# Relative attention: group constants issued by GpSimd, the exponential table loaded behind the bias copies, first shift rows issued by ScalarE

## The edit

`constants` for buffers 1 and 2 moves from ScalarE to GpSimd: buffer 1 ahead of the bias additions, buffer 2 behind the first group's `left_values`. In ScalarE's program a `load_table` of `Exp` takes their place. `shift_rows` becomes a function of the issuing engine; SyncE keeps groups 1 to 3, and ScalarE issues those of group 0 at the end of step 8 (`JLAG - 2`), behind the band of tile 17.

```diff
+        def shift_rows(eng, n):
+            eng.wait_ge(s["shift_ev"], 2 * n + 2)
+            if n >= 3:
+                eng.wait_ge(s["ST"], PER * (n - 2))
+            for g in range(2):
+                for e in range(2):
+                    r = 64 * g + 54 + e
+                    eng.dma_start(Q[n % 3][r:r + 1, :, :].rearrange("r c t -> r (c t)"), mhl[:, n % 2, e, :]
+                                  ).then_inc(s[f"shift_in{n % 2}"], 16)
...
             for n in range(NGRP):
-                shift_rows(n)
+                if n >= 1:
+                    shift_rows(sp, n)
                 diagonals(n)
...
+            constants(pool, 1)
             bias.gpsimd(pool)
             pool.wait_ge(s["bp_in"], 16)
             nc.gpsimd.tensor_tensor(G.xo[:, :, :], G.xo[:, :, :], bp[:, :].unsqueeze(1).to_broadcast([P, NQT, D]),
                                     ALU.add).then_inc(s["bias"], 1)
             left_values(0)
+            constants(pool, 2)
             for g in range(NGRP * NQT):
                 store(g)
...
             bias.scalar(act)
-            constants(act, 1)
-            constants(act, 2)
+            load_table(nc, G, ACT.Exp)
...
                 band(2 * d)
                 probabilities(2 * (d - JLAG) + 1)
                 band(2 * d + 1)
+                if d == JLAG - 2:
+                    shift_rows(act, 0)
```

More of the change, by code:

```diff
@@ L2236, in load_keys @@
                                              [[32 * S, 2], [S, 4], [1, CW]])).then_inc(s[f"k_in{n % 3}"], 16)
[L2239 to L2247, removed]
             def load_bias(n):
```

## The program it belongs to

```python
q, k, v = (qkv[0] * scale, qkv[1], qkv[2])          # 16 heads of 16 features
attn = einsum('bhid,bhjd->bhij', q, k)
attn = attn + take_along_axis(einsum('bhid,hdm->bhim', q, rpe_k_table), idx)
attn = attn + swapaxes(take_along_axis(einsum('bhjd,hdm->bhjm', k * scale, rpe_q_table), idx), 2, 3)
attn = softmax(attn)
out = einsum('bhij,bhjd->bhid', attn, v)
out = out + einsum('inbh,hnd->bhid', segment_sum(attn by bucket), rpe_v_table)
x = x + (out @ w_proj.T + b_proj)
```

## The kernel as it stood

| | before |
|---|---|
| time, median of 3 runs | 477.56 us (475.71 to 490.78) |
| profiled execution, device time | 476.86 us |
| its span, slowest core (core 7) | 475.1 us |
| spans of the 8 cores | 471.8 to 475.1 us |
| busy in the span: TensorE, VectorE, ScalarE, GpSimd | 80%, 69%, 50%, 34% |
| attention loop on core 7, first to last maximum | 301.5 to 424.2 us |

### Profiler output for the unedited kernel

One profiled execution on the slowest core, in us unless ns is written; L12 is line 12 of the kernel. 1 busy time (PEld: TensorE's weight loads), 2 busy tenths in 40 slices (PEclk: granted clock), 3 DMA queues, 4 the chain that ended last, 5 costly groups with the idle time before them and its releaser, 6 DMA issues. The chain is left out here.

```text
span 475.1 us, 13545 instructions; the slowest of 8 cores (471.8 to 475.1 us)
## 1 busy us (share of the span) xinstructions
PE 382.1 (80%) x5587; PEld 243.9 (51%) x5587; DVE 329.6 (69%) x555; ACT 238.6 (50%) x368; POOL 160.0 (34%) x232
## 2 busy tenths in 40 slices
PE   1699398878999879836499999686599999999863
PEld 1365255443467636524466799353355554554442
DVE  3689776589656858988867678588368888861055
ACT  3687453202664268635231543244367776878722
POOL 3035184000000009910390568537054346432000
PEclk9989989879999979986699999889579999999985
DMA  7820039950300043000014336878751754312001
GB/s 202 240 93 1 1 46 124 133 56 1 90 4 4 0 111 85 1 0 1 2 51 148 105 92 139 174 195 219 163 142 70 184 164 110 97 68 46 3 0 46
DMA packets 51929, 40.53 MB, mean 85 GB/s; under 512 B 30006, under 2 KB 48284, under 8 KB 51804
## 3 DMA queue, kind: packets, MB, share of 16 engines
q1 hardware_dynamic: 50236, 33.10, 32.5%
q0 software_dynamic: 1280, 6.29, 3.5%
q10 hardware_dynamic: 352, 0.28, 0.2%
HBM read 21.42 MB, written 12.93 MB: 72 GB/s over the span
## 5 line engine op out<-in xcount | busy, mean ns | idle before, releaser
L2483 DVE TENSOR_REDUCE a1c_nm<-a1c_S 128x1 f32<-128x1024 f32 x58 | 68.8, 1218 | 21.5 <-PE a1c_S L2537 21.5
L2407 ACT ACTIVATE a1c_PT<-a1c_ST 128x1024 f32<-128x1024 f32 x51 | 52.2, 1024 | 13.7 <-PE a1c_ST L2537 13.7
L385 DVE TENSOR_TENSOR f_hlo<-f_h,f_hhi 128x512 f16<-128x512 f32 x32 | 30.5, 953 | 10.0 <-ACT f_hhi L249 9.8
L2425 ACT ACTIVATE a1c_Pb<-a1c_S,a1c_nm 128x192 f32<-128x192 f32 (+1 forms) x58 | 24.0, 416 | 23.4 <-DVE a1c_nm L2483 23.4
L1621 POOL TENSOR_SCALAR a1p_edged<-a1p_edged 128x256 f32<-128x256 f32 x1 | 1.3, 1303 | 99.9 <-DMA a1p_blk<-in_blk_dram 99.9
L2357 POOL TENSOR_TENSOR a1c_lt<-a1c_lt 128x256 f32<-128x256 f32 (+5 forms) x56 | 31.7, 566 | 4.4
L421 PE MATMUL f_psH<-f_xhi,sw1T 128*128 128x512 f16 x64 | 27.7, 433 | 4.3 <-DVE f_xlo L298 4.3
L440 PE MATMUL f_psY<-sw2T,f_hhi 128*128 128x256 f16 x112 | 26.8, 278 | 5.1 <-DVE f_hlo L385 5.1
L243 ACT ACTIVATE f_h<-f_psH,b,a 128x512 f32<-128x512 f32 x32 | 24.8, 776 | 11.7 <-PE f_psH L421 10.7
L2537 PE MATMUL a1c_ST<-a1c_Q,a1c_KR 56*128 56x512 f16 (+5 forms) x140 | 21.2, 309 | 10.7 <-DMA a1c_Q<-a1c_mhl 6.1
L2348 POOL DMA_DIRECT2D a_band<-a1c_Pb x16 | 9.1, 566 | 59.1 <-ACT a1c_Pb L2425 58.8
(11 more groups left out here) (390 smaller groups left out, 1051.2 us busy)
## 6 DMA issues: line engine op xcount, KB each, us to landing
a_band<-a1c_Pb POOLq DMA_DIRECT2D x16, 384.0 KB, 3.2
a_bias<-a1b_G SPq DMA_DIRECT2D x16, 192.0 KB, 3.8
a1c_Dt<-a_band SPq DMA_DIRECT2D x16, 126.0 KB, 2.9
a1c_Q<-a_qk SPq DMA_DIRECT2D x24, 64.0 KB
a1c_KL<-a_qk SPq DMA_DIRECT2D x24, 64.0 KB
a1c_KR<-a_qk SPq DMA_DIRECT2D x24, 64.0 KB
a1c_Gx<-a_bias SPq DMA_DIRECT2D x16, 96.0 KB, 3.2
a1c_Gx<-a_bias SPq DMA_DIRECT2D x16, 80.0 KB, 3.7
```

Source lines behind the costliest of these rows:

```text
L385: nc.vector.tensor_tensor(hlo[:, n % NB, :], h[:, n % NB, :], hhi[:, n % NB, :], ALU.subtract).then_inc(s["hlo"], 1)
L2407: nc.scalar.activation(PT[:, q % 8, :, :], place(q), ACT.Exp).then_inc(s["exp"], 1)
L2425: nc.scalar.activation(Pb[:, band_slot(t), w0:GW], own_scores(t)[:, I * P - 32 + w0:I * P - 32 + GW], ACT.Exp, bias=nm[:, n % 2, col:col + ...
L2483: nc.vector.tensor_reduce(nm[:, n % 2, col:col + 1], own_scores(t), AX.X, ALU.max, negate=True).then_inc(s["max"], 1)
```

## Forecast, written ahead of the run

The prediction took two TensorE waits in the attention stage as the bound. The first score by key 8.8 us sooner, less 0.5 for the low clock, gave 476.86 - 8.3 = 468.6, stated as 468.4 us, range 465.0 to 471.6.

## On the chip

The edit saved 1.5% of the run time.

| | before | after |
|---|---|---|
| time, median (4 runs each, side by side) | 477.39 us (475.71 to 490.78) | 470.38 us (470.06 to 470.76) |
| profiled execution | 476.86 us | 470.47 us |
| its span, slowest core | 475.1 us (core 7) | 468.6 us (core 4) |
| spans of the 8 cores | 471.8 to 475.1 us | 464.0 to 468.6 us |

The ratio is 0.985, with a 95% interval of 0.982 to 0.987: 7.0 us less, within the 2% band. Each ratio compares fast runs alone, as now and then any of these kernels falls into a slower state, here in the run of 490.78 us. The forecast was 468.4 us, the range 465.0 to 471.6.

What follows compares the result with a forecast made beforehand.

Steps and rivals of the forecast that it cites:

- both stalls: Attention stage: TensorE's waits of 4.2 us for ScalarE's first band and 6.1 us for the shift rows would go.
- GpSimd's second cover: GpSimd's eight pairs of bias additions: gaps of about 0.45 us would take up some 3.2 us of delay.
- the first cover: GpSimd's 4.81 us idle gap before its first bias addition would hold eight constant DMAs, 4.4 us.
- Gain at tile 16: VectorE's maximum of tile 16 would come 5.1 us earlier: 3.44 idleness, about 1.5 smaller gaps, 0.2 rate.
- the third part: ScalarE issuing group 0's shift rows: first score by key at 328.2, 8.8 us sooner, between 6.7 and 9.1.
- Price of ScalarE's issues: ScalarE's four shift-row DMAs behind band 17 would take 2.41 us together, between 2.1 and 3.8.
- The clock falls: TensorE's clock still falls on the slowest core: the 1.9 us stay, transposes and fills lose about 0.5.
- rival 3: GpSimd becomes the bound: at 2.5 us a DMA 12 us late, 480.5 us; decision point 2.0 us; chance 0.02.
- Rival 1: TensorE's clock stays up around the first score by key: gain 10.7 us, 466.2 us; chance 0.25.
- Rival 2: A transfer takes the wait's place, shift rows landing late or bias stores holding first exponential: 470.2 to 471.5 us; chance 0.19.
- the first part: Constants issued by GpSimd, taken with the early table load: tile 16 5.1 us earlier, attention start unmoved.
- Rivals 3 and 4: Beside rival 3: only the first part works; gain under 4 us, 473 us or more; chance 0.04.

Runs made afterwards that it cites:

- the first run: Changed kernel with group 0's shift rows left with SyncE, only constants on GpSimd and the early table load: ratio 1.000 to the kernel before.
- the kernel with both moves: Changed kernel with GpSimd issuing group 0's shift rows and the bias stores of groups 2 and 3: ratio 0.989 to the kernel before.

## Looking back

### Why the prediction was right, and where it was off

The mechanism held: both stalls went, the clock still fell, and the time lies in the range, 2.0 us above the forecast. Two of its steps missed, the price of ScalarE's issues with what follows them, and GpSimd's second cover; the second did no harm only because the first cover nearly held. Step by step:

- **Gain at tile 16: 5.1 forecast, 5.13 measured** (24.93 less 19.80). The steady 1.15 us a tile did hold from tile 0: tile 16's maximum is 18.42 us behind the first in the median.
- **"Only the third part turns them into time"**: shown by the first run, ratio 1.000.
- **Price of ScalarE's issues, mis-sized.** I took 2.41 us, with 3.8 as the upper bound. They took 3.47 to 4.34, about 3.95 in the median: 1.5 us too little, and on five of eight cores above my bound. I had priced them by ScalarE's constants (0.53) and SyncE's 2.41, though the earlier trace rows had the share at 0.98 for this place. With the bias stores moved away they cost 2.54 in the median, so the stores have a part in the price; a high share alone does not make it (2.48 us at 0.97). The nearest row was the bias stores' own 7.53 for eight, issued at the same place: it was my bound, and would have been the better value.
- **Their start** came 0.45 us sooner than forecast: ScalarE's queue issued from the start of band 17 (322.00 beside 321.99), not from its end. The earlier trace rows had shown it: the first constant was issued at 297.21, beside a copy that ran from 297.19 to 297.79.
- **Copy, transposes and fills behind them**: 2.33 + 0.5 forecast, 3.57 measured. The low clock makes the transposes slower (1.06 for 0.61) and the fills (1.91 for 1.03). So 8.3 + 0.45 - 1.5 - 0.75 = 6.5 us, and 35.62 less 29.08 is 6.5.
- **The landing isn't waited for**: right but for 0.10 us on core 0, though it took 3.7 us and not 1.7. Issued last at 325.0, they have landed by 328.7 by that median, and the score by key is at 329.77. Issued sooner, by GpSimd, it is waited for.
- **The clock falls**: on seven of eight cores it is 0.50 in 335 to 340; core 0 alone, whose issues took only 3.47 us, stands at 1.00 there, after some 3 us at 0.50. The reason that I gave, PE's standstill while ScalarE issues, is shown at most for cores 0, 3 and 4; on the others the clock fell ahead of it. Cost forecast 1.9, measured 3.0: I took it from three steps that begin 1.5 us behind the first score by key. It is in both kernels, so it moved the forecast by nothing.
- **GpSimd: right by a narrow cover, wrong on the second.** Eight DMAs at 0.55 to 0.60, the first at 0.80, nearly fitted the 4.81 us gap, and the start of the attention moved by 0.26 us. Taken strictly, that was one of my signs of being wrong. But the "slack of 3.2 us in the pairs" does not exist: the small gaps between additions recur with whatever start. Each would-be us of delay passes on in full, so rival 3's point of decision, without the 3.2 us and with the gain as measured, was (4.8 + 6.5) / 8 = 1.4 us a DMA, not 2.0.
- **The table is worth about 0.4 us** at tile 16, not nothing as I had worked out from VectorE being busy with tiles 0 to 2.
- **Keys and constants of later groups** never became late: no wait for them stands among those of after.

**The rivals.** Rival 1 (the clock stays) did not happen. Core 0, where it fell for some 3 us only, comes nearest: its last cast is at 115.55 us against the median of 118.09. Rival 2 names 470.2 to 471.5 us, and 470.38 lies there, but not by its mechanism: but for those 0.10 us no transfer is waited for. That the time falls into its band is chance. Yet the wait for the bias stores was only 0.5 us away, as the runs with GpSimd issuing showed. The Trainium skill (DMA: Bandwidth & Descriptors, Issuing engines are not separate DMA queues) has all issuers share 16 engines, so that only issue time is saved. Here the place in SyncE's queue was worth 6.6 us once the first part was in, and the issue time was not saved but rose, from 2.41 to 3.95 us. Rivals 3 and 4 are refuted: the start moved by 0.26 us, and the gain is beyond 4.

**What stays open.** What lengthens single issues of ScalarE is open, as said. That GpSimd's issue does not grow with the load rests on 1.97 us for four at a share of 0.92, 1.95 at 0.66 (the kernel with both moves, core 4) and 4.06 for eight bias stores at 0.88 to 1.02; the load was not varied by itself. Why the clock falls on five cores ahead of the long standstill, and why the same fills hold it in one execution and not in the next, no run shows.

### What to carry to other kernels

Two stalls in a row are one budget: price the first edit with the second stall in place, since alone it may bring nothing. A DMA that a compute engine issues costs its issue time on that engine, and on ScalarE this was half as much again where SyncE's large stores went out at the same time. Take the price from what is issued at the same place and time, not from the same engine elsewhere, or let an engine issue it that has nothing queued behind. The gaps between the instructions of two engines in lockstep were no slack here: only the wait before the first was.

### What the runs showed of the hardware

- Four 4 KB DMAs from ScalarE took 3.95 us in the median beside SyncE's bias stores and 2.54 with the stores moved away (core 4: 4.34 at a DMA share of 0.97, 2.55 at 0.57), but on single cores also 2.48 at 0.97 and 3.51 at 0.58; from GpSimd 1.97 at 0.92 and 1.95 at 0.66.
- ScalarE's queue issued its first DMA 0.01 us after the start of the activation ahead of it (322.00 and 321.99), the activation itself lasting 0.39.
- GpSimd's DMAs cost it 0.49 to 0.60 us each (3.89 for eight small ones, 4.06 for eight of 192 KB), the first of its constants 0.80.
- A standstill of 3.65 us on PE (core 4) was followed by a granted clock of 0.68 and then 0.50; on five cores the clock was at 0.50 before the standstill, amid pauses of 0.45 to 0.75 us. Where it stays low, six steps cost 3.0 us more (27.9 for 24.83). With the standstill covered by fills, five of eight cores had the full clock from the first score by key on in one execution, and one in the next.
